# Short scores of a causal attention group in banks shared with the output projection, with a new order on TensorE, VectorE and ScalarE

## The chip, the cores and the metric

One core of a Trainium2 chip runs the kernel. The metric is the device time of one execution in microseconds (us), lower is better.

## What is computed

The block is a layer norm of x (2 sequences of 1,024 tokens, 128 wide), then causal attention with 16 heads of 64 and a mixture of 16 experts, both added to x. Cut to what matters here:

```python
q = jnp.einsum('bsd,qd->bsq', xn, wq)            # 16 heads x 64, heads first
kv_latent = jnp.einsum('bsd,ld->bsl', xn, w_kv_down)
k = jnp.einsum('bsl,ql->bsq', kv_latent, w_k_up)
v = jnp.einsum('bsl,ql->bsq', kv_latent, w_v_up)
q = q * cos + _rotate_half(q) * sin
k = k * cos + _rotate_half(k) * sin
scores = jnp.einsum('bhsd,bhtd->bhst', q, k) / jnp.sqrt(jnp.float32(D))
scores = scores + causal
probs = jax.nn.softmax(scores, axis=-1)
out = jnp.einsum('bhst,bhtd->bhsd', probs, v)
return jnp.einsum('bsq,dq->bsd', out, wo)
# x + attention(xn) + experts(xn)
```

## The kernel before

The first 125 us or so hold the layer norm, the routing and the experts. Then the attention runs in GRPS = 64 groups: 8 units (4 quads of heads in each of 2 sequences), in each 2 pairs of heads, and for each pair 4 groups. Group k takes, for the two heads a = 0, 1 of its pair, one long row block of queries (8, 7, 6 or 5 blocks of 128 keys for k % 4 = 0, 1, 2, 3) and one short one (1, 2, 3 or 4 blocks). It is 9 blocks of keys in any case. Rows r = 0, 1 are the long rows of the two heads, r = 2, 3 the short ones.

A group passes through these stages, each on an engine whose order of work is written out by hand:

- TensorE computes long scores (`long_scores`, rows 0 and 1 in banks 0-1 and 2-3 of PSUM) and short scores (`short_scores`, rows 2 and 3 in banks 0 and 1). The two heads use the upper and the lower 64 rows of the array at the same time.
- VectorE takes from PSUM the masked row and its negated maximum in one instruction (`row_max`, line 787). It counts `max_done`.
- ScalarE makes the exponential in place and its sum (`softmax_exp`, line 609), and counts `exp_done`.
- VectorE transposes 32 x 32 blocks of long and short row of one head together (`turn_fast`, line 800), and takes the reciprocals of the sums.
- SyncE moves the transposed blocks between partitions with four DMAs (`exchange`, line 245; buffers of `zig` in a ring of 3, of `fastT` in a ring of 4).
- Three iterations later (LAG) TensorE multiplies with the values (`products`, line 441, bank 6), ScalarE copies the result (`copy_output`), and one iteration after that TensorE projects it (`project`, line 453, banks 7 and 5), ScalarE scales by the reciprocals (`scale_rows`) and GpSimd adds into the accumulator (`add_head`).

In the same iterations TensorE makes one piece of the next units' Q or K before rotation (`rotary`, lines 356 to 359, bank 4 from piece 11 on; four pieces of Q and then four of K for a unit), ScalarE copies it (`copy_rope`), GpSimd rotates it (`rotate`, lines 858 and 867), and SyncE loads half a stack of Q or K (`stack_half`, line 258) every second group. The pieces are used up in iteration 52 of 64, so the last ten groups run without rope.

The main loops, iteration k from -1 on:

- TensorE: long scores of k+1 (wait for all four maxima of group k), projection of k-4, rope, short scores of k+1 (wait for the maximum of long row 0 of the same group, whose banks they take), products of k-3.
- VectorE: maxima of rows 0 and 1 of k+1, transpose of head 0 of k, maxima of rows 2 and 3 of k+1, transpose of head 1 of k, reciprocals.
- ScalarE: scaling of k-4, exponential of row 0 of k+1, rope copy, exponential of row 1, output copy of k-3, exponentials of rows 2 and 3.

Of the kernel before, what the change touches and what calls it, by code (L numbers as in the profile page):

```python
# [14 lines left out]
P = 128  # L15
# [17 lines left out]
LAG = 3  # L33
# [23 lines left out]
LATER = sum(EARLY)  # L57
# [9 lines left out]
    return [k + LATER] if 0 <= k < PIECES * UNITS - LATER else []  # L67


def quarter(e):  # L70
    return slice(e % 4 * QW, e % 4 * QW + QW)


def rope_bank(e):
    return 6 + e % 2 if e < LATER else 4


PAD = E // 2
# [8 lines left out]
def block_kernel(nc, x, wq, w_down, w_kup, w_vup, wo, gate, e_up, e_down, s_up, s_down,  # L87
                 c_rope, c_ident, c_mask, c_sel, c_lower, out):
    ctx = ExitStack()
    with ctx:  # L90
# [74 lines left out]
        def row_ps(k, r):  # L165

            width = blocks_of(k, r) * P
            return long_ps(r)[:, 0:width] if r < 2 else ps[:, r - 2, 0:width]

        def row_sb(k, r):  # L170

# [46 lines left out]
        def _(sp):  # L218
# [41 lines left out]
            for k in range(GRPS):  # L260
                exchange(k)
                n = unit_of(k + 6)
                if (k + 6) % 8 == 0 and 1 <= n < UNITS:
                    sp.wait_ge(short_done, 2 * (8 * n - 4))
                    sp.wait_ge(rot_done, PIECES * n + 4)
                    stack_half(n, 0, 0)
                n = unit_of(k + 4)
                if (k + 4) % 8 == 0 and 1 <= n < UNITS:
                    sp.wait_ge(rot_done, PIECES * (n + 1))
                    stack_half(n, 0, 1)  # L270
                n = unit_of(k + 2)
                if (k + 2) % 8 == 0 and 1 <= n < UNITS:
                    sp.wait_ge(short_done, 2 * 8 * n)
                    stack_half(n, 1, 0)
                if k % 8 == 0 and 1 <= unit_of(k) < UNITS:
                    stack_half(unit_of(k), 1, 1)
                if k == GRPS // 2 + LAG + 3:
                    sp.wait_ge(ad_done, GRPS)
                    sp.dma_start(out_tiles[:, 0:QB, :], acc[:, 0:QB, :]).then_inc(stored, 16)
# [13 lines left out]
        def _(pe):  # L293
# [107 lines left out]
            def scores(k, r, chunk):  # L401

                p, width = pair_of(k), blocks_of(k, r) * P
                rows = slice(width - P, width)
                lo, hi = chunk * TB, min(chunk * TB + TB, width)
                ended = hi == width
                for a in range(2):
                    half = slice(HD * a, HD * a + HD)
                    to = long_ps(a)[:, lo:hi] if r == 0 else ps[:, a, lo:hi]
                    mm = nc.tensor.matmul(to, qk[p][half, 0, rows], qk[p][half, 1, lo:hi], start=True, stop=True)  # L410
                    if ended:
                        mm.then_inc(long_done if r == 0 else short_done, 1)

            def long_scores(k):
                if k:
                    pe.wait_ge(max_done, 4 * k)
                if k % 4 == 0:
                    n, p = unit_of(k), pair_of(k)
                    if n:
                        pe.wait_ge(in_qk[p], 2 * STACK * n)  # L420
                    else:
                        pe.wait_ge(in_first[p], 2 * STACK)
                for chunk in range(2):
                    scores(k, 0, chunk)

            def short_scores(k):
                pe.wait_ge(max_done, 4 * k + 1)
                scores(k, 2, 0)

            def products(k):  # L430
# [14 lines left out]
            def project(k):  # L445
                m0 = unit_of(k) % QUADS * 2 + pair_of(k)
                pe.wait_ge(o_done, k + 1)
                if k:
                    pe.wait_ge(scaled_done, 4 * k)
                for c in range(2):  # L450
                    for a in range(2):
                        half = slice(HD * a, HD * a + HD)
                        last = nc.tensor.matmul(ps[:, 7 - 2 * a, c * P:(c + 1) * P],  # L453
                                                oT[k % 2][half, c * P:(c + 1) * P], mix[half, m0, :],
                                                start=True, stop=True)
                        if c == 1:
                            last.then_inc(proj_pe, 1)
# [31 lines left out]
                        last.then_inc(down_pe, 1)  # L489

            for k in range(-1, GRPS + LAG + 1):
                if 0 <= k and k + 1 < GRPS:
                    long_scores(k + 1)
                if k >= LAG + 1:
                    project(k - LAG - 1)
                for e in pieces_at(k):
                    if e > LATER:
                        pe.wait_ge(rope_act, e - LATER)
                    else:
                        pe.wait_ge(added, 2 * BLOCKS)  # L500
                    rotary(e)
                if k + 1 < GRPS:
                    short_scores(k + 1)
                if LAG <= k < GRPS + LAG:
                    products(k - LAG)

# [1 line left out]
        def _(act):  # L510
# [83 lines left out]
            def scale_rows(k):  # L594
                act.wait_ge(rden_done, k + 1)
                if k >= 2:
                    act.wait_ge(ad_done, 2 * (k - 1))
                for a in range(2):
                    act.wait_ge(proj_pe, 2 * k + a + 1)
                    for c in range(2):  # L600
                        col = ring_col(k, 2 * c + a)
                        copy(scaled[k % 2][:, a, 1 - c, :], ps[:, 7 - 2 * a, c * P:(c + 1) * P],
                             rden[:, col:col + 1]).then_inc(scaled_done, 1)

            def softmax_exp(k, r):
                col = ring_col(k, r)
                act.wait_ge(max_done, 4 * k + r + 1)
                row = row_sb(k, r)
                nc.scalar.activation(row, row, ACT.Exp, bias=negmax[:, col:col + 1], scale=-1.0,  # L609
                                     accum_out=den[:, col:col + 1]).then_inc(exp_done, 1)  # L610
# [5 lines left out]
                copy(raw[:, e % 2], ps[:, rope_bank(e), :].rearrange("p (t n) -> p t n", t=2)).then_inc(rope_act, 1)  # L616

            for k in range(-1, GRPS + LAG + 1):
                if k >= LAG + 1:
                    scale_rows(k - LAG - 1)  # L620
                if k + 1 < GRPS:
                    softmax_exp(k + 1, 0)
                for e in pieces_at(k):
                    copy_rope(e)
                if k + 1 < GRPS:
                    softmax_exp(k + 1, 1)
                if LAG <= k < GRPS + LAG:
                    copy_output(k - LAG)
                if k + 1 < GRPS:
                    softmax_exp(k + 1, 2)  # L630
                    softmax_exp(k + 1, 3)

# [1 line left out]
        def _(dve):  # L636
# [178 lines left out]
                    row_max(0, 1)  # L815
                add_down(w, 1)

            for k in range(-1, GRPS):
                if 0 <= k and k + 1 < GRPS:
                    row_max(k + 1, 0)  # L820
                    row_max(k + 1, 1)
                if k >= 0:
                    turn_fast(k, 0)
                if k + 1 < GRPS:
                    row_max(k + 1, 2)
                    row_max(k + 1, 3)
                if k >= 0:
                    turn_fast(k, 1)
                    reciprocals(k)

# [97 lines left out]
```

## Time and profile before

| | us |
| --- | --- |
| median of 3 runs | 525.41 (521.67 to 530.59) |
| the profiled execution | 527.68 |
| its span | 525.9 |
| TensorE matmuls, busy | 480.3 |
| VectorE, busy | 417.2 |
| ScalarE, busy | 359.8 |
| GpSimd, busy | 310.9 |

Busy times are sums over the whole span. They say which engine works most, and not whether it could have worked sooner; for that one reads stretches of time and the chain of waits. The mean granted clock of TensorE was 0.987 of full speed.

### The profile page before, as it was taken

The page shows a single profiled execution, that of the slowest core. Times are in us where ns is not written, and L with a number is a line of the kernel's source. Part 1 is how long each engine was busy: PE and PEld are TensorE (multiplying, and loading weights), DVE is VectorE, ACT ScalarE, POOL GpSimd, SP SyncE. Part 2 cuts the span into 40 slices and gives each one's busy share as a digit, 9 for nine tenths or more (in the row PEclk, how much of TensorE's full clock was granted, in tenths as well). Part 3 has the DMA queues.
Part 4 walks back from the last instruction along what each step waited for, and adds up shares of the span by engine and source line. Part 5 has one row for each costly group of instructions (what it writes and reads, how often), then busy time and mean ns, then how long its engine had stood idle before and what let it go on. Part 6 is the DMA issues. An engine that isn't in the chain of part 4 may idle for free.

```text
span 525.9 us, 12236 instructions
## 1 busy us (share of the span) xinstructions
PE 480.3 (91%) x4402; PEld 339.2 (64%) x4402; DVE 417.2 (79%) x868; ACT 359.8 (68%) x961; POOL 310.9 (59%) x260
## 2 busy tenths in 40 slices
PE   2799999998689999999999999999999999888884
PEld 2657667765346767676667667676766766565564
DVE  5577653734889899899989998998999898999950
ACT  2365222224658888888889888888888888878762
POOL 1202410400558898888988898888888898322242
PEclk9999999999889999999999999999999999999997
DMA  9710000400478888888888888888998888898782
GB/s 274 211 41 1 1 1 0 161 0 2 109 209 226 255 233 250 249 229 251 264 235 239 265 228 250 231 253 243 278 273 233 242 249 245 244 252 258 187 224 87
DMA packets 53629, 101.02 MB, mean 192 GB/s; under 512 B 9136, under 2 KB 16192, under 8 KB 53440
## 3 DMA queue, kind: packets, MB, share of 16 engines
q1 hardware_dynamic: 51008, 98.78, 66.8%
q10 hardware_dynamic: 2560, 1.45, 1.0%
q8 instruction: 35, 0.57, 0.4%
q14 instruction: 26, 0.21, 0.1%
HBM read 6.37 MB, written 1.05 MB: 14 GB/s over the span
## 4 chain that ended last, share of the span: by engine, by line
PE 62%; DVE 17%; issue 14%; DMA 2%; ACT 2%; SPq 1%; DVEq 0%; POOLq 0%; POOL 0%; ACTq 0%
PE ps L410 25%; PE ps L441 11%; DVE prob L787 9%; PE ps L468 5%; PE ps L486 5%; PE ps L356 5%; DVE zig L800 5%; PE ps L453 2%; DVE negmax L787 2%; PE ps L326 1%; PE ps L470 1%; SPq L245 1%; DMA acc<-x 1%; PE ps L372 1%; PE ps L391 1%
## 5 line engine op out<-in xcount | busy, mean ns | idle before, releaser
L787 DVE CUSTOM_DVE_ANT_0 prob<-ps,mask 128x1024 f32<-128x1024 f32 (+7 forms) x256 | 181.8, 746 | 35.6 <-PE ps L410 34.9
L609 ACT ACTIVATE prob<-prob,negmax 128x1024 f32<-128x1024 f32 (+7 forms) x256 | 198.9, 783 | 13.3 <-DVE negmax L787 13.3
L410 PE MATMUL ps<-qk 64*128 64x512 f32 (+3 forms) x768 | 161.0, 524 | 21.7 <-DVE negmax L787 19.3
L800 DVE STREAM_TRANSPOSE zig<-prob 128x1152 f32<-128x1152 f32 x128 | 175.7, 1373 | 0.0
L858 POOL TENSOR_TENSOR prod<-raw,rope 128x1024 f32<-128x1024 f32 x53 | 125.8, 2373 | 56.6 <-issue 30.2
L441 PEld LDWEIGHTS ps<-fastT,latp 128*64 128x64 f32 x2304 | 126.1, 138 | 29.4 <-issue 24.5
L441 PE MATMUL ps<-fastT,latp 128*64 128x128 f32 x2304 | 141.5, 277 | 2.5 <-DMA fastT<-zig 2.5
L876 POOL TENSOR_TENSOR acc<-acc,scaled 128x256 f32<-128x256 f32 x128 | 93.6, 732 | 72.9 <-ACT scaled L512 65.8
L410 PEld LDWEIGHTS ps<-qk 64*128 64x128 f32 x768 | 64.0, 187 | 82.8 <-DVE negmax L787 43.3
L867 POOL TENSOR_TENSOR roped<-prod 128x512 f32<-128x512 f32 x64 | 81.6, 1275 | 38.7 <-DVE prod L679 34.6
L512 ACT ACTIVATE scaled<-ps,rden 128x128 f32<-128x128 f32 x256 | 73.2, 369 | 44.3 <-PE ps L453 44.3
L586 ACT ACTIVATE hid<-ps 128x512 f32<-128x512 f32 x32 | 19.1, 598 | 50.1 <-PE ps L470 50.1
L609 ACT ACTIVATION_READ_ACCUMULATOR prob<-prob,negmax 128x1 f32 x256 | 53.0, 207 | 0.0
L807 DVE TENSOR_TENSOR hid<-hid,ps 128x512 f32<-128x512 f32 x32 | 22.0, 687 | 36.5 <-ACT hid L586 36.3
L453 PEld LDWEIGHTS ps<-mix,oT 64*128 64x128 f32 x512 | 37.4, 188 | 14.8 <-issue 6.6
L512 ACT ACTIVATE oT<-ps 128x256 f32<-128x256 f32 x64 | 24.9, 389 | 25.5 <-PE ps L441 24.3
L453 PE MATMUL ps<-mix,oT 64*128 64x128 f32 x512 | 39.7, 273 | 2.4 <-ACT oT L512 2.4
L486 PEld LDWEIGHTS ps<-down,hid 128*128 128x128 f32 x256 | 32.9, 192 | 8.5 <-DVE hid L807 6.3
L356 PE MATMUL ps<-xT,wqT 128*128 128x256 f32 x128 | 35.5, 399 | 0.0
L468 PE MATMUL ps<-xT,up 128*128 128x512 f32 x64 | 32.8, 594 | 0.8 <-ACT shared_out L512 0.8
L486 PE MATMUL ps<-down,hid 128*128 128x128 f32 x256 | 33.3, 275 | 0.0
L512 ACT ACTIVATE raw<-ps 128x512 f32<-128x512 f32 x53 | 32.2, 608 | 0.0
(112 smaller groups left out, 297.7 us busy)
## 6 DMA issues: line engine op xcount, KB each, us to landing
fastT<-zig SPq DMA_DIRECT2D x256, 288.0 KB, 4.7
qk<-roped SPq DMA_DIRECT2D x32, 512.0 KB, 5.9
rope<-c_rope SPq DMA_DIRECT2D x1, 1536.0 KB, 11.3
acc<-x SPq DMA_DIRECT2D x2, 512.0 KB, 5.6
wq_raw<-wq ACTq DMA_DIRECT2D x1, 512.0 KB, 6.5
wo_raw<-wo ACTq DMA_DIRECT2D x1, 512.0 KB, 7.4
sel_raw<-c_sel SPq DMA_DIRECT2D x1, 512.0 KB, 7.4
down<-e_down SPq DMA_DIRECT2D x1, 512.0 KB, 8.5
```

What stands on the lines that cost most here:

```text
L356: last = nc.tensor.matmul(to, wqT[:, w, :], xT[:, tokens], start=True, stop=True)
L410: mm = nc.tensor.matmul(to, qk[p][half, 0, rows], qk[p][half, 1, lo:hi], start=True, stop=True)
L441: last = nc.tensor.matmul(to, latp[:, first + kb, :], fastT[s][:, :, a, at, :], start=(at == 0), stop=(at == QB))
L453: last = nc.tensor.matmul(ps[:, 7 - 2 * a, c * P:(c + 1) * P], oT[k % 2][half, c * P:(c + 1) * P], mix[half, m0, :], start=True, stop=True)
L486: last = nc.tensor.matmul(ps[:, 4 + d // ECH, i * P:(i + 1) * P], hid[:, c, i * P:(i + 1) * P], down[:, c, :], start=(c == 0 and i == 0), ...
L512: return nc.scalar.activation(dst, src, ACT.Copy, scale=scale)
L609: nc.scalar.activation(row, row, ACT.Exp, bias=negmax[:, col:col + 1], scale=-1.0, accum_out=den[:, col:col + 1]).then_inc(exp_done, 1)
L787: nc.vector.tensor_tensor_reduce(row_sb(k, r), row_ps(k, r), mask[:, S - width:], -1.0, 3e38, ALU.add, ALU.min, accum_out=negmax[:, col:co ...
L800: nc.vector.transpose(zig[k % ZIGS][:, :, a].rearrange("p c b n -> p b c n"), prob[k % 2][a][:].rearrange("p (b c n) -> p b c n", b=QB + 1 ...
L858: nc.gpsimd.tensor_tensor(prod[:, e % 2], raw[:, e % 2].unsqueeze(2).broadcast_to([P, 2, 2, QW]), turns(e), ALU.mult).then_inc(rope_pool, 1)
L867: nc.gpsimd.tensor_tensor(roped[n % 2][:, z // 4, :, quarter(e)], prod[:, e % 2, 0], prod[:, e % 2, 1], ALU.add).then_inc(rot_done, 1)
L876: nc.gpsimd.tensor_tensor(rows, rows, scaled[k % 2][:, a], ALU.add).then_inc(ad_done, 1)
```

## The change

The short scores move from banks 0 and 1 to banks 4 and 5. The projection moves from banks 7 and 5 to the same banks 4 and 5, and rope from bank 4 to bank 7. TensorE's order in an iteration becomes short scores, long scores, projection, products, rope. VectorE takes the short maxima of the next group, a transpose, the long maxima, a transpose; ScalarE the two short exponentials, the scaling, a long exponential, the output copy, a long exponential, the rope copy. The waits follow: short scores wait for the short maxima and the scaling of earlier groups, the projection waits for the short maxima of the group whose scores were just made, and two of SyncE's loads wait for long scores where they waited for short ones. Group 0 keeps the order long, short.

```diff
--- before.py
+++ after.py
@@ -67,12 +67,17 @@
     return [k + LATER] if 0 <= k < PIECES * UNITS - LATER else []
 
 
+def row_order(k):
+
+    return (0, 1, 2, 3) if k == 0 else (2, 3, 0, 1)
+
+
 def quarter(e):
     return slice(e % 4 * QW, e % 4 * QW + QW)
 
 
 def rope_bank(e):
-    return 6 + e % 2 if e < LATER else 4
+    return 6 + e % 2 if e < LATER else 7
 
 
 PAD = E // 2
@@ -165,7 +170,7 @@
         def row_ps(k, r):
 
             width = blocks_of(k, r) * P
-            return long_ps(r)[:, 0:width] if r < 2 else ps[:, r - 2, 0:width]
+            return long_ps(r)[:, 0:width] if r < 2 else ps[:, r + 2, 0:width]
 
         def row_sb(k, r):
 
@@ -261,7 +266,7 @@
                 exchange(k)
                 n = unit_of(k + 6)
                 if (k + 6) % 8 == 0 and 1 <= n < UNITS:
-                    sp.wait_ge(short_done, 2 * (8 * n - 4))
+                    sp.wait_ge(long_done, 2 * (8 * n - 4))
                     sp.wait_ge(rot_done, PIECES * n + 4)
                     stack_half(n, 0, 0)
                 n = unit_of(k + 4)
@@ -270,7 +275,7 @@
                     stack_half(n, 0, 1)
                 n = unit_of(k + 2)
                 if (k + 2) % 8 == 0 and 1 <= n < UNITS:
-                    sp.wait_ge(short_done, 2 * 8 * n)
+                    sp.wait_ge(long_done, 2 * 8 * n)
                     stack_half(n, 1, 0)
                 if k % 8 == 0 and 1 <= unit_of(k) < UNITS:
                     stack_half(unit_of(k), 1, 1)
@@ -406,25 +411,35 @@
                 ended = hi == width
                 for a in range(2):
                     half = slice(HD * a, HD * a + HD)
-                    to = long_ps(a)[:, lo:hi] if r == 0 else ps[:, a, lo:hi]
+                    to = long_ps(a)[:, lo:hi] if r == 0 else ps[:, 4 + a, lo:hi]
                     mm = nc.tensor.matmul(to, qk[p][half, 0, rows], qk[p][half, 1, lo:hi], start=True, stop=True)
                     if ended:
                         mm.then_inc(long_done if r == 0 else short_done, 1)
 
-            def long_scores(k):
-                if k:
-                    pe.wait_ge(max_done, 4 * k)
+            def stacked(k):
                 if k % 4 == 0:
                     n, p = unit_of(k), pair_of(k)
                     if n:
                         pe.wait_ge(in_qk[p], 2 * STACK * n)
                     else:
                         pe.wait_ge(in_first[p], 2 * STACK)
+
+            def long_scores(k):
+                if k:
+                    pe.wait_ge(max_done, 4 * k)
+                else:
+                    stacked(k)
                 for chunk in range(2):
                     scores(k, 0, chunk)
 
             def short_scores(k):
-                pe.wait_ge(max_done, 4 * k + 1)
+                if k:
+                    stacked(k)
+                    pe.wait_ge(max_done, 4 * k - 2 if k > 1 else 4)
+                    if k > LAG + 2:
+                        pe.wait_ge(scaled_done, 4 * (k - LAG - 2))
+                else:
+                    pe.wait_ge(added, 2 * BLOCKS)
                 scores(k, 2, 0)
 
             def products(k):
@@ -447,10 +462,11 @@
                 pe.wait_ge(o_done, k + 1)
                 if k:
                     pe.wait_ge(scaled_done, 4 * k)
+                pe.wait_ge(max_done, min(4 * (k + LAG + 2) + 2, 4 * GRPS))
                 for c in range(2):
                     for a in range(2):
                         half = slice(HD * a, HD * a + HD)
-                        last = nc.tensor.matmul(ps[:, 7 - 2 * a, c * P:(c + 1) * P],
+                        last = nc.tensor.matmul(ps[:, 4 + a, c * P:(c + 1) * P],
                                                 oT[k % 2][half, c * P:(c + 1) * P], mix[half, m0, :],
                                                 start=True, stop=True)
                         if c == 1:
@@ -489,20 +505,20 @@
                         last.then_inc(down_pe, 1)
 
             for k in range(-1, GRPS + LAG + 1):
-                if 0 <= k and k + 1 < GRPS:
-                    long_scores(k + 1)
+                if k + 1 < GRPS:
+                    short_scores(k + 1)
+                    if k >= 0:
+                        long_scores(k + 1)
                 if k >= LAG + 1:
                     project(k - LAG - 1)
+                if LAG <= k < GRPS + LAG:
+                    products(k - LAG)
                 for e in pieces_at(k):
                     if e > LATER:
                         pe.wait_ge(rope_act, e - LATER)
                     else:
-                        pe.wait_ge(added, 2 * BLOCKS)
+                        pe.wait_ge(rope_dve, LATER)
                     rotary(e)
-                if k + 1 < GRPS:
-                    short_scores(k + 1)
-                if LAG <= k < GRPS + LAG:
-                    products(k - LAG)
 
 
 
@@ -599,12 +615,12 @@
                     act.wait_ge(proj_pe, 2 * k + a + 1)
                     for c in range(2):
                         col = ring_col(k, 2 * c + a)
-                        copy(scaled[k % 2][:, a, 1 - c, :], ps[:, 7 - 2 * a, c * P:(c + 1) * P],
+                        copy(scaled[k % 2][:, a, 1 - c, :], ps[:, 4 + a, c * P:(c + 1) * P],
                              rden[:, col:col + 1]).then_inc(scaled_done, 1)
 
             def softmax_exp(k, r):
                 col = ring_col(k, r)
-                act.wait_ge(max_done, 4 * k + r + 1)
+                act.wait_ge(max_done, 4 * k + row_order(k).index(r) + 1)
                 row = row_sb(k, r)
                 nc.scalar.activation(row, row, ACT.Exp, bias=negmax[:, col:col + 1], scale=-1.0,
                                      accum_out=den[:, col:col + 1]).then_inc(exp_done, 1)
@@ -616,19 +632,19 @@
                 copy(raw[:, e % 2], ps[:, rope_bank(e), :].rearrange("p (t n) -> p t n", t=2)).then_inc(rope_act, 1)
 
             for k in range(-1, GRPS + LAG + 1):
+                if k + 1 < GRPS:
+                    for r in row_order(k + 1)[:2]:
+                        softmax_exp(k + 1, r)
                 if k >= LAG + 1:
                     scale_rows(k - LAG - 1)
                 if k + 1 < GRPS:
-                    softmax_exp(k + 1, 0)
-                for e in pieces_at(k):
-                    copy_rope(e)
-                if k + 1 < GRPS:
-                    softmax_exp(k + 1, 1)
+                    softmax_exp(k + 1, row_order(k + 1)[2])
                 if LAG <= k < GRPS + LAG:
                     copy_output(k - LAG)
                 if k + 1 < GRPS:
-                    softmax_exp(k + 1, 2)
-                    softmax_exp(k + 1, 3)
+                    softmax_exp(k + 1, row_order(k + 1)[3])
+                for e in pieces_at(k):
+                    copy_rope(e)
 
 
 
@@ -815,18 +831,18 @@
                     row_max(0, 1)
                 add_down(w, 1)
 
-            for k in range(-1, GRPS):
-                if 0 <= k and k + 1 < GRPS:
-                    row_max(k + 1, 0)
-                    row_max(k + 1, 1)
-                if k >= 0:
-                    turn_fast(k, 0)
+            row_max(0, 2)
+            row_max(0, 3)
+            for k in range(GRPS):
                 if k + 1 < GRPS:
                     row_max(k + 1, 2)
                     row_max(k + 1, 3)
-                if k >= 0:
-                    turn_fast(k, 1)
-                    reciprocals(k)
+                turn_fast(k, 0)
+                if k + 1 < GRPS:
+                    row_max(k + 1, 0)
+                    row_max(k + 1, 1)
+                turn_fast(k, 1)
+                reciprocals(k)
```

## Rows read from the trace of the kernel before

**Rows 1.** Busy time by stretch: window, TensorE, weight loads, VectorE, ScalarE, GpSimd, clock, DMA share, GB/s
```profile
380.00:440.00 60.00, 58.71 (x606) 41.25 (x604) 55.09 (x112) 50.75 (x143) 51.47 (x41) 1.00 0.89 247
440.00:500.00 60.00, 52.33 (x580) 36.39 (x576) 55.87 (x116) 47.31 (x138) 20.51 (x25) 1.00 0.86 237
...
148.00:150.00 2.00, 2.00 (x6) 0.35 (x2) 0.27 (x2) 0.00 (x0) 0.91 (x1) 0.50 0.44 90
```

**Rows 2.** Chain that ended last, one iteration: start, duration in us, what
```profile
308.53 1.28 PE ps L410 x8
309.81 0.45 PE ps L453 x8
310.26 1.06 PE ps L356 x4
311.32 1.06 PE ps L410 x4
312.38 2.12 PE ps L441 x36
314.50 1.97 PE ps L410 x8
```

**Rows 3.** The same chain: short scores of two blocks; rope of a K quarter
```profile
323.85 0.63 PE ps L410 x4
...
428.81 0.32 PE ps L358
...
429.48 1.06 PE ps L410 x4
```

**Rows 4.** Groups of instructions by shape, from 120 us: count, busy us, mean ns
```profile
L441 PE MATMUL ps<-fastT,latp 128*64 128x128 f32 x2304 | 141.5, 277 | 2.5 <-DMA fastT<-zig 2.5
...
L453 PE MATMUL ps<-mix,oT 64*128 64x128 f32 x512 | 39.7, 273 | 2.4 <-ACT oT L512 2.4
L356 PE MATMUL ps<-xT,wqT 128*128 128x256 f32 x100 | 28.3, 405 | 0.0
```

**Rows 5.** The chain: long scores of groups 44, 52, 56 and 60
```profile
385.27 1.97 PE ps L410 x8
...
432.65 1.97 PE ps L410 x8
...
455.88 2.03 PE ps L410 x8
...
479.18 2.03 PE ps L410 x8
```

**Rows 6.** Timeline of VectorE, group 4: start, duration in us, instruction
```profile
150.31 1.22 DVE L787 CUSTOM_DVE_ANT_0 prob<-ps,mask 128x1024 f32<-128x1024 f32 x1 [2.04 <-PE ps L410]
...
155.59 0.13 DVE L794 RECIPROCAL rden<-den 128x4 f32<-128x4 f32 x1
```

**Rows 7.** Timeline of VectorE, the two short maxima of four blocks
```profile
312.64 0.65 DVE L787 CUSTOM_DVE_ANT_0 prob<-ps,mask 128x512 f32<-128x512 f32 x1
...
313.22 0.68 DVE L787 CUSTOM_DVE_ANT_0 prob<-ps,mask 128x512 f32<-128x512 f32 x1
```

**Rows 8.** Timeline of TensorE, long scores of groups 1, 4, 5, with the wait before
```profile
128.83 1.77 PE L410 MATMUL ps<-qk 64*128 64x512 f32 x8 [1.08 <-DVE negmax L787]
...
146.98 3.31 PE L410 MATMUL ps<-qk 64*128 64x512 f32 x8 [1.87 <-DVE negmax L787]
...
154.43 1.77 PE L410 MATMUL ps<-qk 64*128 64x512 f32 x8 [0.23 <-DVE negmax L787]
```

**Rows 9.** Timeline around a rotation and its half load; landing of 28 half loads
```profile
301.64 2.37 POOL L858 TENSOR_TENSOR prod<-raw,rope 128x1024 f32<-128x1024 f32 x1 [0.42 <-ACT raw L512]
...
304.09 1.27 POOL L867 TENSOR_TENSOR roped<-prod 128x512 f32<-128x512 f32 x1
...
307.35 1.83 SPq L258 DMA_DIRECT2D qk<-roped  x1
...
DMA to landing us min/median/max: 4.9/6.0/7.0
```

## The prediction

> **What bounds the kernel now.** The page's busy times name TensorE first and VectorE second. The table by stretches says where: from 380 to 440 us TensorE is busy 58.71 of 60 us, VectorE 55.09, ScalarE 50.75, GpSimd 51.47, all at the full clock; from 440 to 500 VectorE leads with 55.87 against 52.33 [rows 1]. An engine that busy can still be held by its own order of work, so the next view is the chain that ended last. One iteration of it is TensorE alone: long scores 1.28, projection 0.45, rope 1.06, short scores 1.06, products 2.12, and the next long scores start at once: 5.97 us [rows 2]. So in these iterations TensorE itself is the bound, and the question is what those five stages are made of.
>
> Short scores of 4 and of 2 blocks of keys take 1.06 and 0.63 [rows 2, 3]: about 0.213 us per block and 0.21 that is there whatever the width. Long scores of 5 blocks fit (1.07 + 0.21 = 1.28); products stream 9 blocks (1.92 + 0.20); rope streams 4 (0.85 + 0.21). The projection streams 2 blocks, 0.43, and takes 0.45: it alone pays nothing, and it alone follows a stage in the same tile shape (64*128 after 64*128; rope is 128*128, products 128*64 [rows 4]). So I read the 0.21 as the price of a change of tile shape, four times per group now: products to long, projection to rope, rope to short, short to products. The rope of a K quarter takes 428.81 to 429.48 = 0.67 instead of 1.06 [rows 3], a group then is 5.58.
>
> The other bound is a loop. Short scores lie in the banks of long row 0, so long scores of the next group wait for all four row maxima: long scores, two maxima, a transpose, two short maxima, long scores. Where the loop rules, the chain leaves TensorE. Over eight groups, 385.27 to 432.65, the mean is 47.38 / 8 = 5.92; in the last ten groups, without rope, 455.88 to 479.18 is 23.30 / 4 = 5.82 [rows 5]. VectorE without a wait needs 150.31 to 155.72 = 5.41 for a group (maxima, two transposes, and the reciprocals that end it) [rows 6]. ScalarE needs 50.75 / 60 x 5.92 = 5.0 and GpSimd 5.1 by the same division [rows 1].
>
> **The change part by part.** *Tile shapes.* The new order is short, long, projection (all 64*128), products, rope: three changes of shape, not four. Bounds: nothing, if the 0.21 belongs to something else, to 0.21 per group. I take 0.21, since only the projection is without it. A Q group becomes 5.76 and a K group 5.37. The Trainium skill, TensorEngine Tiling (Array Packing), Key Properties, has it that changing the tiling mode, not just the tile, drains TensorE; by that rule the 0.21 goes too, and the gain of this item is the same 0.21, while without a price per change it would be nothing. The rows agree: 0.45 against 1.28 and 1.06.
>
> *The loop.* Short scores move to banks 4 and 5 and wait for the short maxima of the group before, the first in VectorE's new order, long done. Long scores wait for the long maxima of the group before; VectorE then does a transpose, reciprocals, two short maxima and a transpose (1.29 + 0.13 + 0.5 to 1.27 + 1.29) before it wants the new ones, and long scores take at most 1.71. This stall is gone, and the short maxima are what VectorE now waits for.
>
> *The new wait.* The projection shares banks 4 and 5, so it waits for the short maxima of the same group. They run while TensorE does the long scores. With 4 short blocks they take 312.64 to 313.91 (the read of its accumulator behind it) = 1.27 [rows 7], the long scores beside them only 5 x 0.213 = 1.07. VectorE starts about 0.03 after scores end (scores of 146.98 end at 150.29, the maximum starts at 150.31 [rows 6, 8]); for the way back I take 0.06. A stage begun after a wait pays 0.28 over its columns (1.77 for 7 blocks at 128.83 [rows 8]) where the projection paid 0.02. So one group in four loses 0.03 + 1.27 + 0.06 - 1.07 + 0.26 = 0.55. A block is worth 0.135 in a maximum ((1.22 - 0.68) / 4 [rows 6, 7]), so with 3 short blocks it is 1.00 against 1.28: hidden, by 0.19. Queued behind this wait are products and rope, and behind those the next short scores, so it is paid in full. Bounds: nothing (if the end of the maxima is earlier than it looks) to what VectorE's lateness adds: 0.5 late at every short row would make 1.05 there and 0.58 at 3 blocks. Between them I take VectorE on time, since its 5.41 is below the new TensorE sums: four K groups are 4 x 5.37 + 0.55 = 22.0 against 21.6.
>
> *Rope group:* eight groups are 4 x 5.76 + 4 x 5.37 + 2 x 0.55 = 45.6, against 47.4: 1.8 saved in eight, 0.22 each. Groups 5 to 53 are 49: 10.8 us.
>
> *Last ten groups.* TensorE needs 1.92 + 0.21 + 0.45 + 2.12 = 4.70, so VectorE sets 5.41; now 5.81. Nine intervals x 0.40 = 3.6 us. After the last maxima both orders have the same transposes, transfers and projection: nothing.
>
> *Start.* Short scores of group 0 now wait for the last addition of the expert sums; VectorE did their maxima right behind that addition, and now has to wait for scores of 0.28 + 0.21: 0.45 lost. Then groups 1 to 5 go at VectorE's 5.41 instead of 25.6 us from 128.83 to 154.43 [rows 8]. Some of that is long scores at half clock: those of 146.98 took 3.31 for 8 blocks (1.99 by the terms above), the granted clock being 0.50 (1.2 GHz) from 148 to 150, after an idle time of 1.87 [rows 1, 8]. Without a slow clock 25.6 - 21.6 - 0.45 = 3.5 is saved; with twice this 1.3 lost again 0.9. I take 2.5, a little over the middle: VectorE no longer stands at the long scores, so part of a slow stage is hidden.
>
> *ScalarE and GpSimd.* ScalarE does the same work in another order: short exponentials, rescaling, long, output copy, long, rope copy. It keeps 0.6 us of slack, and the first transpose of a group is asked for some 3 us after its long maximum, with 1 us of exponential to do: nothing. If that cover went, VectorE would be late and the new wait above would grow. GpSimd gets its rope about 2 us later in the iteration, its order stays, 5.1 against 5.65: nothing in its own rate.
>
> *SyncE.* The two half loads that waited for short scores now wait for long ones; SyncE stands there behind an exchange that waits for a transpose behind those very maxima: nothing. The half load of Q and K that needs the newest rotated piece was issued at 307.35, behind four exchanges, while the rotation had ended at 305.36; such loads land within 4.9 to 7.0 us [rows 9], and this one is wanted at 314.5 [rows 2]. So there is about 1 us of room now. In the new order the rotation ends some 10.6 us into its iteration (VectorE ends the second long maximum near 0.9 + 0.75 + 1.29 + 2.04 = 5.0, ScalarE's output copy, exponential and rope copy are estimated at 2 us behind it, the product of 2.37 and the sum of 1.27 follow [rows 9]), landing at 16.6, wanted after 5.37 + 5.76 + 6.31 = 17.4: 0.8 of room, nothing. Products find their transfer early: landed by about 16, wanted at 19.
>
> **Sum:** 10.8 + 3.6 + 2.5 = 16.9 us. The profiled execution has a span of 525.9 and took 527.68; the median shown is 525.41. 525.4 - 16.9 = 508.5 (509.0 in span).
>
> **Rivals.** *VectorE arrives late at the short rows.* For it: in K groups its 5.41 and TensorE's 5.37 nearly meet, and a transpose can wait for ScalarE. If it is 0.25 late in every group, four groups lose 0.80 + 0.33 where I have 0.55: 0.145 x 49 = 7.1 us, 515.6; if 0.5 late, about 522. Against: all its idle time falls ahead of the short rows, so it catches up.
>
> *The change of shape costs what it cost.* If the 0.21 goes with a stage's first load of weights, the 10.3 us of it stay away: 518.8. Against: the projection loads new weights too.
>
> *The half load is late.* If GpSimd falls back by one rotation (3.65 us), it lands 2.9 us late in seven units: 508.5 + 20 = 528.5, about as before. Against: its 5.1 of 5.65.
>
> *Slower: the clock falls.* TensorE idles now in two places per group where it waits for maxima. If the half clock seen at 142 to 144 us comes in the last ten groups, the columns double: 2 x (1.92 + 0.43 + 1.92) + 0.4 = 8.9 against 5.41, 3.5 x 10 = 35 us, 543; it decides from eight such groups on. Against: from 440 to 500 TensorE is busy 87%, as it would be then, with the clock at 1.00 [rows 1]. The Trainium skill, TensorE: Matmul & The Clock Gate, Part 1, says that the default state is throttled and activity releases the throttle. By that, idle gaps are what to fear, and the trace agrees for the start alone.
>
> **Chances.** Forecast 0.58 (its own range 502 to 514); VectorE late 0.20, half of it over 515; shape price stays 0.12; half load late 0.04; clock 0.06. Two per cent is about what a measurement of this kernel can tell from no change, and 2% below 525.4 is 514.9. Faster: 0.57 + 0.10 = 0.67; same: 0.01 + 0.10 + 0.12 + 0.04 = 0.27; slower 0.06. The range 502 to 522 leaves out the clock, the late half load and a little at both ends.
>
> **What would show it.** In the chain of the new profile: short and long scores with no 0.21 between them, 9 blocks in about 2.13; projection 0.45 behind it, but after a wait for a maximum where the long row has 5 blocks; starts of groups eight apart near 45.6 us; VectorE's idle time ahead of short rows, not long ones; the last ten groups 5.41 apart; no wait of TensorE for the half loads. Wrong would be: a period of 5.9 with the projection waiting for maxima in most groups (first rival), five stages that still sum to 5.97 (second), short scores at every fourth group waiting for a transfer (third), a granted clock under 1 past 160 us (fourth).

## The result and the profile after

| | before | changed |
| --- | --- | --- |
| median | 528.0 us (4 runs, 521.67 to 531.43; three of them are those of the table before, of median 525.41) | 506.94 us (4 runs, 504.65 to 510.05) |
| ratio | | 0.966, 95% interval 0.961 to 0.972 |
| span of the profiled execution | 525.9 | 502.8 |
| TensorE, VectorE, ScalarE, GpSimd busy | 480.3, 417.2, 359.8, 310.9 | 462.9, 416.1, 365.7, 308.9 |

A second set of runs gave 0.965 (0.961 to 0.969). The kernel is 3.4% faster; the prediction had 508.5 of 525.4, a ratio of 0.968.

The chain that ended last, of the changed kernel, from group 32 (one block in the short row, a Q piece of rope) to group 36; columns are start, duration and what:

```profile
301.76 2.14 PE ps L415 x12
303.90 0.45 PE ps L469 x8
304.35 2.12 PE ps L456 x36
306.46 1.06 PE ps L361 x4
307.52 2.14 PE ps L415 x12
...
313.28 2.14 PE ps L415 x12
315.42 0.65 PE ps L469 x8
...
318.85 1.11 PE ps L415 x4
...
321.26 0.14 issue
321.39 0.72 PE ps L469 x8
...
324.90 2.14 PE ps L415 x12
```

L415 are the scores, L469 the projection, L456 the products, L361 to L364 the rope. These rows answer to [rows 2, 3]. Short and long scores are one stage now: 9 blocks in 2.14, so 1.92 of columns and 0.21 once, where they were 1.28 + 1.06 = 2.34. Groups 32 and 33 last 307.52 - 301.76 = 5.76 and 313.28 - 307.52 = 5.76, as the sum had it. In group 34 (3 short blocks) the projection takes 0.65 and not 0.45, though the chain shows no wait. In group 35 (4 short blocks) the chain leaves TensorE for the short maxima, and the projection takes 0.72 behind the wait.

VectorE over group 32, from its timeline:

```profile
302.22 0.29 DVE L803 CUSTOM_DVE_ANT_0 prob<-ps,mask 128x128 f32<-128x128 f32 x1 [0.39 <-PE ps L415]
...
302.64 1.37 DVE L816 STREAM_TRANSPOSE zig<-prob 128x1152 f32<-128x1152 f32 x1
303.94 1.22 DVE L803 CUSTOM_DVE_ANT_0 prob<-ps,mask 128x1024 f32<-128x1024 f32 x1
...
306.23 1.38 DVE L816 STREAM_TRANSPOSE zig<-prob 128x1152 f32<-128x1152 f32 x1
...
308.19 0.43 DVE L803 CUSTOM_DVE_ANT_0 prob<-ps,mask 128x256 f32<-128x256 f32 x1 [0.53 <-PE ps L415]
```

The long maximum of 8 blocks starts as soon as the transpose lets it; before, VectorE stood 2.04 us ahead of one like it [rows 6]. Its idle time lies ahead of the short rows now, 0.39 and 0.53 us in these Q groups, 0.36 in group 35 and none in group 36, behind the one whose projection had waited.

Busy time by stretch, to be set beside [rows 1] (window, TensorE, weight loads, VectorE, ScalarE, GpSimd, clock, DMA share, GB/s):

```profile
380.00:440.00 60.00, 58.57 (x630) 42.94 (x627) 56.98 (x119) 53.31 (x147) 50.16 (x42) 1.00 0.89 251
...
138.00:142.00 4.00, 3.21 (x8) 1.03 (x8) 3.78 (x9) 3.09 (x9) 2.48 (x2) 0.63 0.80 211
...
444.00:464.00 20.00, 18.17 (x207) 12.89 (x206) 20.00 (x43) 16.98 (x50) 4.39 (x7) 1.00 0.92 265
```

With rope TensorE is as full as before and gets more groups done. Without rope VectorE is busy 20.00 of 20 us. Within the attention the granted clock fell once, near its start, and in none of the later stretches.

Where the time went, section by section, from the starts of the score stages and the end of VectorE's last transpose in the two timelines:

| section | before | changed | difference | forecast |
| --- | --- | --- | --- | --- |
| to the first long scores | 123.36 | 117.19 | -6.2 | 0 |
| on to group 5 | 31.1 | 28.0 | -3.1 | -2.5 |
| groups 5 to 53, with rope | 290.2 | 283.0 | -7.3 | -10.8 |
| last ten groups, to the last transpose | 61.6 | 56.7 | -5.0 | -3.6 |
| on to the end | 19.6 | 18.0 | -1.6 | 0 |
| from the first long scores | 402.5 | 385.6 | -16.9 | -16.9 |

The first section holds no edit, so its 6.2 us are not counted as the change's. It ended at 117.28 in the changed kernel's second profile and 121.9 or 122.9 in those of two kernels below. So the kernels are compared from their first long scores on, and by the time of eight groups, which repeats to 0.01 us or so where no load is late: 46.27 us in both profiles of the changed kernel (301.69 to 347.96, 301.81 to 348.07), 47.38 before (385.27 to 432.65 [rows 5]).

This gain of 1.11 us in eight groups is the sum of three parts, and not the price of tile shapes alone. The stages by themselves take 4 x 5.97 + 4 x 5.58 = 46.20 before and 4 x 5.76 + 4 x 5.37 = 44.52 now: 1.68 saved. Before, the loop through VectorE added 47.38 - 46.20 = 1.18, and it is gone. What TensorE stood idle for in that loop, from 160 to 440 us:

```profile
PE ps L410 <- DVE negmax L787: 3.5, 18, 0.2
```

The columns are us in total, times, longest. 3.5 us in these 280 are half of the 1.18 in eight groups; the other half, presumably in waits too short for this list and in the later start behind a wait, was not followed up. Against the two savings stand the new waits for the short maxima: 46.27 - 44.52 = 1.75, as much as the shapes gave.

### The profile page after: what moved, and what is told of

It reads as the page before. It is cut to its first block, busy times and chain, and to the rows that moved or that the text cites. A ratio compares the mean times of both kernels' runs of the same rounds, so it can differ in the third digit from the quotient of the medians.

```text
span 502.8 us, 12274 instructions
## 1 busy us (share of the span) xinstructions
PE 462.9 (92%) x4395; PEld 336.1 (67%) x4402; DVE 416.1 (83%) x868; ACT 365.7 (73%) x961; POOL 308.9 (61%) x260
## 4 chain that ended last, share of the span: by engine, by line
PE 74%; DVE 13%; issue 7%; DMA 2%; ACT 2%; SPq 1%; DVEq 0%; POOLq 0%; POOL 0%; ACTq 0%
PE ps L456 21%; PE ps L415 20%; PE ps L361 6%; PE ps L469 6%; DVE zig L816 6%; PE ps L484 6%; PE ps L502 5%; DVE prob L803 4%; PE ps L363 2%; PE ps L364 1%; SPq L250 1%; DMA acc<-x 1%; DMA fastT<-zig 1%; PE ps L377 1%; PE ps L486 1%
## 5 line engine op out<-in xcount | busy, mean ns | idle before, releaser
L415 PE MATMUL ps<-qk 64*128 64x512 f32 (+3 forms) x768 | 144.1, 506 | 7.6 <-DVE negmax L803 5.7
L456 PE MATMUL ps<-fastT,latp 128*64 128x128 f32 x2304 | 139.9, 276 | 2.4 <-DMA fastT<-zig 2.4
L456 PEld LDWEIGHTS ps<-fastT,latp 128*64 128x64 f32 x2304 | 124.5, 137 | 11.7 <-DMA fastT<-zig 2.8
L415 PEld LDWEIGHTS ps<-qk 64*128 64x128 f32 x768 | 66.6, 187 | 65.9 <-issue 47.8
L469 PEld LDWEIGHTS ps<-mix,oT 64*128 64x128 f32 x512 | 36.9, 187 | 30.1 <-issue 23.3
L469 PE MATMUL ps<-mix,oT 64*128 64x128 f32 x512 | 43.0, 285 | 10.7 <-DVE negmax L803 8.3
L625 ACT ACTIVATION_READ_ACCUMULATOR prob<-prob,negmax 128x1 f32 x256 | 49.3, 193 | 0.0
L361 PE MATMUL ps<-xT,wqT 128*128 128x256 f32 x128 | 35.5, 400 | 0.1
```

The lines of the kernel that those rows point to most:

```text
L361: last = nc.tensor.matmul(to, wqT[:, w, :], xT[:, tokens], start=True, stop=True)
L456: last = nc.tensor.matmul(to, latp[:, first + kb, :], fastT[s][:, :, a, at, :], start=(at == 0), stop=(at == QB))
L469: last = nc.tensor.matmul(ps[:, 4 + a, c * P:(c + 1) * P], oT[k % 2][half, c * P:(c + 1) * P], mix[half, m0, :], start=True, stop=True)
```

## The experiments

**Does the 0.21 belong to the change of tile shape?** Two kernels keep all work and add changes of shape. The first puts rope between scores and projection (all diffs below are shortened; `...` stands for what is left out):

```diff
-                if k >= LAG + 1:
-                    project(k - LAG - 1)
-                if LAG <= k < GRPS + LAG:
-                    products(k - LAG)
-                for e in pieces_at(k): ...
+                for e in pieces_at(k): ...
+                if k >= LAG + 1:
+                    project(k - LAG - 1)
+                if LAG <= k < GRPS + LAG:
+                    products(k - LAG)
```

> The changed kernel with one move: in every iteration TensorE makes the rope piece between the long scores and the projection, so the order is short, long, rope, projection, products. The projection then comes long after the short maxima (no wait, which costs the changed kernel 0.68 us in a group with 5 long blocks and 0.20 in one with 6), but it is no longer next to stages of its own tile shape: four changes of shape per group instead of three. Theory (0.21 us per change of tile shape): groups of 5.97 (Q) and 5.58 (K), 46.2 us for eight groups against 46.3 in the changed kernel, so the same total, about 0.966 of before; the projection stage takes 0.64 in the chain instead of 0.45. Rival (the 0.21 belongs to something else in the old order): groups of 5.76 and 5.37, 44.5 us for eight, some 11 us less in all, 0.945 of before, projection 0.45.

Measured: ratio 0.972 (0.967 to 0.976); eight groups in 46.39 us (259.70 to 306.09). Its chain:

```profile
271.83 2.13 PE ps L415 x12
273.97 0.31 PE ps L363
...
274.63 0.65 PE ps L469 x8
...
277.39 2.14 PE ps L415 x12
...
286.80 0.87 ACT scaled L531 x3
...
290.20 0.49 ACT raw L531
290.74 0.39 PE ps L363
```

A K group is 277.39 - 271.83 = 5.56 and the projection takes 0.65: the fourth change is paid, and the theory's 46.2 is met, the rival's 44.5 is not. From 155 to 425 us the profile lists no wait of TensorE any more. What was not expected is the second half of the rows: once in four groups ScalarE, with scaling, exponentials and output copy behind a later projection, makes its rope copy so late that the chain runs through it, and the group takes 0.14 us more. From the first long scores on the order costs 3 us against the changed one (388.8 against 385.6). The groups with rope explain 0.7 of them ((46.39 - 46.27) / 8 x 49); another 2.1 are two waits of TensorE for a half load of Q or K near the end (0.44 us at 444.32, 1.67 at 466.77).

The second cuts each piece of rope in two (`rotary` is told which half to make) and puts one half between short and long scores, five changes of shape per group:

```diff
                 if k + 1 < GRPS:
                     short_scores(k + 1)
+                for e in pieces_at(k - 1):
+                    rotary(e, (1,))
+                if k + 1 < GRPS:
                     if k >= 0:
                         long_scores(k + 1)
...
-                    rotary(e)
+                    rotary(e, (0,))
```

> The changed kernel, with each rope piece cut in its two halves: one at the end of the iteration as now, the other between the next short scores and long scores. The work is the same, the changes of tile shape are five per group instead of three, and the half piece gives the short maxima time, so the waits of the projection should go. Theory: + 0.42 - 0.22 per group, eight groups in 47.9 against 46.3, about 10 us more than the changed kernel in all, 0.985 of before. Rival (no price per change of shape): the waits go and nothing is added, 44.5 for eight groups, 0.945. In both ScalarE's rope copy comes about 1.5 us later, so a half load of Q or K may arrive up to 1 us late once in eight groups.

Measured: ratio 0.983 (0.978 to 0.988), 1.7% below the kernel before; eight groups in 47.72 (259.48 to 307.20). Its chain over one Q group with 2 short blocks (L416 scores, L470 projection, L457 products):

```profile
265.07 0.63 PE ps L361 x2
265.70 0.63 PE ps L416 x4
266.34 0.63 PE ps L361 x2
266.97 1.71 PE ps L416 x8
268.67 0.44 PE ps L470 x8
269.12 2.12 PE ps L457 x36
```

Two halves of rope are 1.26 where the whole was 1.06, and two stages of scores are 2.34 where the one was 2.14. Each change added its 0.2, and the projection, whose shape follows the long scores, still pays none. 47.72 stands beside 47.9 expected, and beside 44.5 if changes were free. So three, four and five changes per group have been measured with the same work, and the price is the same each time. The Trainium skill, TensorEngine Tiling (Array Packing), Key Properties, says that a change of mode drains the engine; these chains agree, with 0.2 us for one.

The weight loads of the changed kernel show where the 0.2 us lie (PEld is the weight load; one takes 0.19 us):

```profile
309.17 0.74 PEld L469 LDWEIGHTS ps<-mix,oT 64*128 64x128 f32 x8
...
313.21 0.95 PEld L415 LDWEIGHTS ps<-qk 64*128 64x128 f32 x8 [0.33 <-issue]
...
315.32 0.55 PEld L469 LDWEIGHTS ps<-mix,oT 64*128 64x128 f32 x8 [0.30 <-issue]
```

In group 33 the projection's first load starts at 309.17, 0.49 us before the scores end at 309.66, and is hidden behind them. The scores at 313.28 follow rope, which has another shape, and their first load starts at 313.21, as rope ends: nothing hides it. The third row is the projection of group 34, which follows scores of its own shape and pays 0.2 all the same; it is taken up below.

**Is the other loss the wait for the short maxima?** In groups with 5 long blocks alone, the piece of rope (`rope_pieces`, the loop over the pieces under a name) goes ahead of the projection:

```diff
+                if (k + 1) % 4 == 3:
+                    rope_pieces(k)
                 if k >= LAG + 1:
                     project(k - LAG - 1)
                 if LAG <= k < GRPS + LAG:
                     products(k - LAG)
-                for e in pieces_at(k): ...
+                if (k + 1) % 4 != 3:
+                    rope_pieces(k)
```

> The changed kernel, with the rope piece ahead of the projection only in groups whose long rows have 5 blocks, where the projection waits for the short maxima. Theory (wait of 0.68 there, price of a change of shape 0.21): 0.47 us saved in each such group, eight groups in 45.3 instead of 46.3, about 12 such groups, 5 to 6 us less in all, 0.955 of before. Rival (VectorE is late at the short rows and passes its delay on, wherever TensorE waits): the wait moves to the next stage that needs VectorE, eight groups stay at 46.3, 0.966.

Measured: ratio 0.960 (0.956 to 0.964), eight groups in 45.30 us (258.73 to 304.03). Its chain, over a group with 5 long blocks:

```profile
275.88 2.14 PE ps L415 x12
278.02 0.31 PE ps L363
...
278.69 0.65 PE ps L469 x8
279.33 2.12 PE ps L456 x36
281.45 2.14 PE ps L415 x12
```

The group lasts 281.45 - 275.88 = 5.57 where its like in the changed kernel lasted 324.90 - 318.85 = 6.05: 0.48 saved, with 0.47 expected, and from 155 to 425 us the profile lists no other wait of TensorE instead. From the first long scores it takes 379.9 against 385.6, though it waits 1.4 us for a half load at 461.18, where the changed kernel waited 0.29. By the medians of one set of runs it is 506.75 against 509.35 us, and the intervals of the two ratios overlap, so these runs alone do not tell the two kernels apart. In the profiles the first section took 122.9 us here and 117.3 there; how it went in the other runs is not known. A second set of runs:

> The kernel with the rope piece ahead of the projection in groups of 5 long blocks, once more: eight groups in 45.3 us, some 5 us less than the changed kernel where the start is the same, 0.955 to 0.960 of before.

Measured: 0.959 (0.953 to 0.964), eight groups in 45.30 (258.73 to 304.03), 382.5 us from the first long scores; the changed kernel's two profiles have 385.6 and 386.8. So this is the fastest version found: about 1% below the changed kernel by the sections from the first long scores on, 0.5 to 0.8% by the ratios, which their intervals leave open, and about 4% below the kernel before.

**Does VectorE's slack absorb a later short maximum?** The transpose of head 0 moves ahead of the short maxima:

```diff
+                turn_fast(k, 0)
                 if k + 1 < GRPS:
                     row_max(k + 1, 2)
                     row_max(k + 1, 3)
-                turn_fast(k, 0)
-                if k + 1 < GRPS:
                     row_max(k + 1, 0)
```

> The changed kernel with one move on VectorE: the transpose of head 0 comes ahead of the short maxima of the next group, not behind them. VectorE's work is the same, and it idles 0.4 to 0.55 us ahead of the short maxima now, so they end about 0.85 us later. Theory (the projection's wait for the short maxima is what TensorE loses): rows of 1 short block still in time, of 2, 3 and 4 blocks 0.55, 1.0 and 1.5 us lost; eight groups in 50.7 against 46.3, 27 us slower than the changed kernel, about 1.02 of before. Rival (VectorE's slack takes it up): eight groups in 46.3, 0.966.

Measured: ratio 0.979 (0.973 to 0.986), eight groups in 47.37 (305.44 to 352.81), between the theory's 50.7 and the rival's 46.3 and nearer the rival. VectorE over groups of 1 and 2 short blocks:

```profile
304.40 1.38 DVE L816 STREAM_TRANSPOSE zig<-prob 128x1152 f32<-128x1152 f32 x1
...
307.68 1.22 DVE L803 CUSTOM_DVE_ANT_0 prob<-ps,mask 128x1024 f32<-128x1024 f32 x1 [1.21 <-PE ps L415]
...
311.33 1.34 DVE L816 STREAM_TRANSPOSE zig<-prob 128x1152 f32<-128x1152 f32 x1
312.60 0.39 DVE L803 CUSTOM_DVE_ANT_0 prob<-ps,mask 128x256 f32<-128x256 f32 x1
```

The direction holds and the size does not: of the 4.4 us expected, 1.1 came. The transpose needs no scores, so it fills the time in which VectorE had been idle and the short maxima end less late than I had set down. A new loss appears that I had not: at the long row of 8 blocks VectorE now stands 1.21 us for the long scores, since no transpose covers them any more, and is late in the next group. In the changed kernel that transpose is the cover.

**Banks alone, and order alone.** First the kernel before, in its order, with the new banks:

```diff
-    return 6 + e % 2 if e < LATER else 4
+    return 6 + e % 2 if e < LATER else 7
-            return ... else ps[:, r - 2, 0:width]
+            return ... else ps[:, r + 2, 0:width]
-                    pe.wait_ge(max_done, 4 * k)          # long scores
+                    pe.wait_ge(max_done, 4 * k - 2)
-                pe.wait_ge(max_done, 4 * k + 1)          # short scores
+                    pe.wait_ge(max_done, 4 * k)
+                        pe.wait_ge(scaled_done, 4 * (k - LAG - 1))
+                pe.wait_ge(max_done, min(4 * (k + LAG + 2), 4 * GRPS))   # projection
```

> The kernel before, in its old order on every engine, with the banks of the changed one alone: short scores and projection in banks 4 and 5, rope in bank 7. Long scores then wait for the long maxima of the group before and not for all four, so the old loop is cut. But short scores now come after a projection into the same banks, and wait until ScalarE has scaled it (1.14 us for four copies, of which a Q piece of rope covers 1.06 and a K piece 0.67). Theory: four changes of shape as before, 5.97 and 5.58 us of stages, 0.35 to 0.7 of wait at the short scores, eight groups in about 50 against 47.3 before, and about 6.2 per group in the last ten; 15 to 20 us slower than before, 1.03 to 1.04. Rival (cutting the loop is what the change lives on, the order matters little): eight groups in 46.3 and 0.98 of before.

Measured: ratio 1.029 (1.021 to 1.037), slower than before; eight groups in 50.96 us (293.28 to 344.24). The chain and the waits of TensorE (L410 scores, L459 projection, L446 products):

```profile
291.44 0.49 PE ps L459 x8
...
292.00 1.15 ACT scaled L518 x4
293.15 0.14 issue
293.28 0.49 PE ps L410 x4
...
PE ps L410 <- ACT scaled L518: 40.0, 58, 1.4
```

The loop through VectorE is gone, and a worse wait has come: the short scores wait for the scaling of a projection that TensorE has just made.

Then the changed kernel, in its order, with the short scores back in banks 0 and 1 (they no longer wait for the scaling; projection and rope keep their new banks):

```diff
-            return ... else ps[:, r + 2, 0:width]
+            return ... else ps[:, r - 2, 0:width]
-                    pe.wait_ge(max_done, 4 * k)          # long scores
+                    pe.wait_ge(max_done, 4 * k + 2)
-                    pe.wait_ge(max_done, 4 * k - 2 if k > 1 else 4)   # short scores
+                    pe.wait_ge(max_done, 4 * k)
-                pe.wait_ge(max_done, min(4 * (k + LAG + 2) + 2, 4 * GRPS))   # projection
```

> The changed kernel in its new order on every engine, with the short scores back in banks 0 and 1, so that they wait for all long maxima of the group before, and the long scores wait for the short maxima of their own group. Theory: TensorE stands still for the short maxima in every group (0.5 to 1.27 us and the way there and back), eight groups in about 55 against 46.3, some 60 us slower than the changed kernel, about 1.09 of before. Rival (other engines' work fills the gap): less than 1.0.

Measured, in one run: 575.78 us beside 528.2 before, 1.09; eight groups in 54.64 us (341.80 to 396.44). The waits of TensorE:

```profile
PE ps L415 <- DVE negmax L801: 68.7, 67, 1.4
```

One in every group, of 1.0 us in the mean, and the long scores behind it pay 0.28 for being begun again. So neither half of the change, in the one form in which each was tried, gives anything: banks alone 1.029, order alone 1.09 (one run, without an interval), both 0.966. The banks give the short scores a place that their own group's long row does not need, and the order puts scaling and maxima where TensorE has other work.

> The changed kernel once more, beside the others of this call: ratio 0.966 to before, eight groups in 46.3 us, a wait of the projection for the short maxima in every group with 5 long blocks, first part up to the first long scores of group 0 differing by some microseconds from the last profile.

Measured: 0.965 (0.961 to 0.969), 46.27 us for eight groups, 504.1 us of span, the first long scores at 117.28.

## Why the prediction was right, and where its terms were off

*What bounds the kernel.* Right for the most part. TensorE's stages are the bulk of the rope groups before and after, with 1.18 us in eight groups for the loop before and 1.75 for the new waits after, where the sum had 1.2 and 1.1. In the last ten groups VectorE is busy 20.00 of 20 us.

*The price of a change of shape.* Right at 0.21: 5.76 for a Q group, 5.37 for a K group (330.26 less 324.90 in the changed kernel's chain is 5.36), and confirmed by the kernels with four and five changes.

*The new wait.* The mechanism was right and the size was short. For 4 short blocks the step had 0.55; the chain shows 6.05 for a K group that would be 5.37, so 0.68. The wait was 321.39 - 318.85 - 2.13 = 0.41 where the step had 0.29: the way back from a maximum to TensorE, taken as 0.06, took 0.15, and the two maxima 1.30 and not 1.27. Starting again cost 0.27, where the step had 0.26. For 3 short blocks the step said "hidden, by 0.19", at no cost, and this was its wrong term. The wait is hidden, but the projection starts like one behind a change of shape, 0.65. VectorE's second maximum of that group ends at 315.20 and the stage before ends at 315.42. The projection's first weight load starts at 315.32, 0.12 behind the maximum, where in group 33 it started 0.49 ahead of the end of the scores. So here the wait was hidden and the load of 0.19 us was not: of the 0.22 us between 315.20 and 315.42 the way back took 0.12. Two such groups and two with 0.13 too little in eight are 0.66 us, which is 46.27 against the 45.6 predicted. By this count it is 4.0 us in 49 groups; the section fell 3.5 short of its 10.8.

*The last ten groups.* The step took 5.41 for a group of VectorE. Where it has no waits it is 21.23 / 4 = 5.31, from one transpose to the same one four groups on:

```profile
443.73 1.29 DVE zig L816
...
464.96 1.29 DVE zig L816
```

The reciprocals' 0.13 lies half inside the next instruction, and [rows 6] had counted it whole. Nine times 0.1 is most of the 1.4 us that this section gave beyond the forecast.

*The start.* 3.1 us against 2.5. The slow clock came again, once and not twice: long scores of group 4 took 3.62 us from 138.79, behind 2.17 us idle, with the clock at 0.63 from 138 to 142.

*The end.* "Nothing" was wrong by 1.6 us: the last products took 3.86 us before, at a granted clock of 0.54 and 0.61, and 2.21 after at 1.00. This does not go with the order of work: they took 3.77 in the second profile of the kernel with rope first at 5 blocks, whose order is the new one, and 2.19 in the kernel with the banks alone, whose order is the old one. So the 1.6 us are luck. The prediction had the slow clock "for the start alone"; the trace before has it here too.

```profile
516.14 3.86 PE ps L441 x36
...
494.74 2.21 PE ps L456 x36
```

*ScalarE, GpSimd, SyncE.* Nothing, as said, but for 0.3 us. The half load that needs the newest piece is the closest: SyncE waited for the rotation in all seven units, and TensorE for the load once, 0.29 us at 460.16, where the step had 0.8 of room.

```profile
SPq L263 <- POOL roped L883: 5.0, 7, 1.0
...
DMA to landing us min/median/max: 4.4/5.6/7.2
```

*The rivals.* VectorE is not late: between 302 and 331 us it starts on every short row within 0.05 us of the end of its scores or idles ahead of it, though it is only just in time in group 36. The second rival failed, since the old price of four changes did not stay. The half load came in time but for 0.3 us. The clock did not fall in the last ten groups. The sum met the measured 16.9 us by luck: the rope groups' missing 3.5 us were made up by the last ten groups, the start and the end, 3.6 us together. The total is better than its parts.

## What to carry to other kernels

On TensorE, count the changes of tile shape in one turn of the loop: a stage that streams the same columns was 0.2 us cheaper behind one of its own shape, in stages of 2 blocks as of 9, and short stages feel it most. Before two stages are put together for that, look at what covers each wait: the banks alone cost 2.9% here and the order alone 9%, since each put a stage right behind the one whose result in the same bank another engine had still to read. A wait that ends just in time is not free either: with 0.1 us to spare it cost as much as a change of shape. And a change of shape can be worth its price where it removes a longer wait: 0.21 paid for 0.68 in one group of four was the last 1%.

## What was not expected of the hardware

- The first section, which no kernel edits, took 117 or 122 to 123 us. In the two profiles the same 32 matmuls of 80 columns took 277 ns each or 423 ns, while the clock's rows read 1.00 in both:

```profile
L326 PE MATMUL ps<-tokenT,xT 128*128 128x80 f32 x32 | 7.1, 423 | 0.7 <-ACT xT L512 0.7
...
L331 PE MATMUL ps<-tokenT,xT 128*128 128x80 f32 x32 | 3.8, 277 | 0.7 <-ACT xT L528 0.7
```

  The first is of the kernel before, the second of the changed one. The long kind stood beside a granted clock of 0.51 and 0.50 from 20 to 30 us in the kernel with rope first in every group and in the second profile of the one with rope first at 5 blocks, with the same 424 ns. So it is by all signs the lower of the two levels of the clock (1.2 and 2.4 GHz), and a row of 1.00 does not rule that out. The order of work in the loop does not decide it: of the kernels with the new order two had the short kind in their only profile and two the long one. Whether it is chance or belongs to each program is open, as both profiles of the changed kernel were short and both of the kernel with rope first at 5 blocks long. It is a third of what the change gave, so a comparison of medians needs more runs than one of groups inside the loop.
- From the end of what it waited for to its start, the projection took 0.14 us and so did the short scores of the kernel with the banks alone, while long scores took 0.04 before and in the kernel with the order alone. The slower ones stand behind two or three waits in a row, the others mostly behind one. No run varied that, so the cause stays open.
